# Attention scores over 96 rows of the array: both batches' rows interleaved in one operand, single buffers and another order of the work

**Profile.** The page is one execution under the profiler, slowest core; times in us unless marked ns, Lnnn a source line. Parts: engine busy times, 40 slices in busy tenths (PEclk is TensorE's granted clock), DMA queues, the critical chain, the costliest instruction groups (busy, mean ns, idle before and its releaser), DMA issues.

```text
span 1033.4 us, 21197 instructions
## 1 busy us (share of the span) xinstructions
PE 910.6 (88%) x7882; PEld 688.9 (67%) x7882; DVE 755.9 (73%) x1167; ACT 684.6 (66%) x995; POOL 550.7 (53%) x362
## 2 busy tenths in 40 slices
PE   1556799899999899999988999999998999999996
PEld 0333467677776577777766777777776777777776
DVE  4677558777777677777887777778777777876645
ACT  1134477677776666777777677767776677776674
POOL 4333355656565365566554556656655666663233
PEclk8656689999999799999999999999999999999999
DMA  4825555566666446666655566666665666665120
GB/s 144 127 44 86 93 99 105 100 121 121 112 111 105 94 92 116 117 100 114 122 106 101 106 115 111 109 108 122 116 114 98 113 115 126 113 108 95 41 57 31
DMA packets 123478, 106.72 MB, mean 103 GB/s; under 512 B 22000, under 2 KB 123120, under 8 KB 123376
## 3 DMA queue, kind: packets, MB, share of 16 engines
q1 hardware_dynamic: 123376, 105.37, 56.2%
HBM read 36.11 MB, written 8.91 MB: 44 GB/s over the span
## 4 chain that ended last, share of the span: by engine, by line
PE 74%; DVE 11%; ACT 5%; DMA 3%; issue 3%; SPq 3%; POOL 1%; DVEq 0%; ACTq 0%; POOLq 0%
PE y_bank L858 17%; PE u_bank L820 13%; PE score_banks L803 10%; PE max_banks L787 8%; PE ga L844 7%; PE gb L844 7%; DVE mx L626 4%; ACT probs L498 4%; PE ga L745 3%; DVE cnt L592 3%; PE ga L721 3%; PE ga L754 3%; PE gb L721 2%; PE ga L764 2%; DMA sums<-usb 1%
## 5 line engine op out<-in xcount | busy, mean ns | idle before, releaser
L626 DVE TENSOR_REDUCE mx<-max_banks 128x4 f32<-128x1024 f32 x256 | 313.2, 1223 | 100.4 <-PE max_banks L787 100.0
L498 ACT ACTIVATE probs<-score_banks 128x1024 f32<-128x1024 f32 x256 | 262.4, 1025 | 118.1 <-PE score_banks L803 109.1
L373 POOL TENSOR_TENSOR hid_lo<-hidden,hid_hi 128x512 fp32r<-128x512 f32 x128 | 175.7, 1381 | 96.7 <-ACT hid_hi L432 96.5
L803 PE MATMUL score_banks<-stack 50*128 50x256 f32 x1024 | 133.5, 341 | 44.6 <-ACT probs L498 40.6
L858 PE MATMUL y_bank<-wproj_hi,hid_hi 128*128 128x256 f32 x512 | 162.3, 317 | 0.4 <-POOL hid_lo L373 0.4
L820 PE MATMUL u_bank<-probs,vp 128*32 128x256 f32 x2048 | 151.7, 429 | 0.1
L787 PE MATMUL max_banks<-stack 48*128 48x256 f32 x1024 | 125.7, 326 | 29.4 <-DVE mx L626 28.5
L803 PEld LDWEIGHTS score_banks<-stack 50*128 50x128 f32 x1024 | 80.7, 195 | 99.2 <-ACT probs L498 73.3
L858 PE MATMUL y_bank<-wproj_hi,hid_lo 128*128 128x256 f32 x512 | 143.8, 281 | 0.0
L858 PE MATMUL y_bank<-wproj_lo,hid_hi 128*128 128x256 f32 x512 | 143.5, 280 | 0.0
L639 DVE TENSOR_TENSOR turned<-qk,sin_sb 32x1024 f32<-32x1024 f32 x64 | 100.3, 1567 | 35.9 <-ACT qk L450 25.3
(11 more groups left out here) (92 smaller groups left out, 1766.8 us busy)
## 6 DMA issues: line engine op xcount, KB each, us to landing
stack<-parts SPq DMA_DIRECT2D x192, 256.0 KB, 6.6
xa<-in_x SPq DMA_DIRECT2D x32, 256.0 KB, 3.0
ca<-in_ctx SPq DMA_DIRECT2D x32, 256.0 KB, 2.9
xr<-in_x SPq DMA_DIRECT2D x32, 256.0 KB, 2.8
oc<-usb SPq DMA_DIRECT2D x128, 64.0 KB, 2.5
rec<-scratch SPq DMA_DIRECT2D x128, 64.0 KB, 2.3
out<-fo SPq DMA_DIRECT2D x32, 256.0 KB, 2.1
stack<-mparts SPq DMA_DIRECT2D x128, 8.0 KB
```

Of the source, the lines that this page charges most:

```text
L373: nc.gpsimd.tensor_tensor(hid_lo[:, f, :, :], hid[f % 2], hid_hi[:, f, :, :].bitcast(F32), ALU.subtract).then_inc(lo_done, 1)
L498: nc.scalar.activation(probs[:, 2 * (h % 4):2 * (h % 4) + 2, :, :], score_banks[:, :, :].rearrange("p b (n t) -> p b n t", n=2), ACT.Exp, ...
L626: nc.vector.tensor_reduce(mx[u.par][:, :, :, h], max_banks[:, :, :].rearrange("p b (n t) -> p n b t", n=2), AX.X, ALU.max, negate=True).th ...
L803: last = nc.tensor.matmul(score_banks[:, b, half * T:(half + 1) * T], k[rows, half * 128:half * 128 + 128], q[rows, :], start=True, stop=True)
```

**Old kernel.**

- measured, median of 3: 1041.5 us (1040.64 to 1051.83)
- the profiled execution: its own time: 1035.17 us
- its span: 1033.4 us
- mean granted TensorE clock: 0.935
- TensorE busy, matmuls (PE): 910.6 us, 88%
- VectorE busy (DVE): 755.9 us, 73%
- ScalarE busy (ACT): 684.6 us, 66%
- GpSimd busy (POOL): 550.7 us, 53%
- DMA traffic: 106.72 MB, mean 103 GB/s

**Reference program.**

```python
def attention(x, c, Wq, bq, Wk, bk, Wv, bv, Wo, bo):        # x, c: (64, 128, 256)
    q = rope(split_heads(Wq @ x + bq))                      # (64, 8 heads, 256 positions, 16)
    k = rope(split_heads(Wk @ c + bk))
    v = split_heads(Wv @ c + bv)
    p = softmax(q @ k.T / sqrt(16), axis=-1)
    return Wo @ merge_heads(p @ v) + bo

def ffn(x, W_fc, W_proj):                                   # 256 -> 1024 -> 256
    y = square(relu(x @ W_fc.T)) @ W_proj.T
    mem, count = 0, 0
    for _ in range(5):
        mem = 0.9 * mem + y - (mem > 1)
        count += mem > 1
    return count / 5

x = x + tanh(g_xattn[0]) * attention(layernorm(x), ctx, ...)
x = x + tanh(g_ffn[0]) * ffn(layernorm(x), W_fc, W_proj)
```

**Modification.** The two batches' rows are interleaved in one operand of 96 rows. k is held once for both batches. q is held twice, once per batch, with zeros in the rows of the other batch. Each score matmul thus runs over 96 rows (98 with the maximum), where before it ran over 48 (50) in one half of the array. The number of matmuls stays. The zeros and the ones are written once at the start, by DMA from a small tile. The stacking of a unit takes 12 DMAs in place of 6, for the same bytes.

Several tiles have one buffer in place of two or share memory (qk, the rotated part in place, xh, xl, relu with hid, the raw weights under other tiles). The waits for the shared PSUM banks ga and gb follow whoever held the bank last. The slots of all steps are new, and the first and last four units have offsets of their own. The split of the weights is cut into pieces on ScalarE and GpSimd, each with a slot.

```diff
-KROWS = 3 * D
+KROWS = NB * 3 * D
...
-    "q": [46], "k": [47], "v": [47], "max": [69, 72, 76, 79, 87, 91, 100, 107], "turn_max": [107],
-    "score": [65, 70, 74, 78, 84, 90, 91, 96], "v_product": [76, 88, 101, 103], "wo": [107],
-    "turn": [51], "fc": [59, 63, 69, 72], "proj": [83, 90, 107, 109, 111, 117, 117, 117],
-    "q_out": [13], "k_out": [15], "v_out": [17], "ctx_high": [72], "xn_high": [71],
-    "exp": [24, 29, 37, 37, 38, 43, 54, 58], "u_out": [45, 68], "xh": [17],
-    "relu": [20, 28, 57, 63], "square": [21, 28, 67, 74], "high": [23, 38, 67, 75], "y_out": [18],
-    "ctx_low": [54], "rs1": [31], "scaled": [14], "rope": [28], "gated": [43], "x2": [71],
-    "low": [29, 30, 63, 63], "stats1": [52], "norm1": [61], "xn_low": [70], "turned": [16, 17],
-    "take_max": [26, 30, 34, 36, 43, 56, 58, 65], "max_parts": [73], "recip": [18], "stats2": [9],
-    "inverse2": [59], "xl": [16], "count": [19, 26, 29, 33, 37, 46], "load_x": [27],
-    "load_ctx": [46], "load_residual": [23], "stack": [56], "stack_max": [61], "move_sums": [6],
-    "move_v": [12], "put_sums": [22], "spread_sums": [43], "store": [53], "high_qk": [37],
-    "low_qk": [30],
+    "q": [15], "k": [18], "v": [32], "max": [44, 49, 53, 58, 64, 69, 77, 83], "turn_max": [87],
+    "score": [47, 49, 52, 55, 61, 67, 72, 79], "v_product": [54, 65, 86, 86], "wo": [86],
+    "turn": [41], "fc": [46, 48, 50, 60], "proj": [71, 73, 90, 94, 100, 103, 107, 107],
+    "q_out": [4], "k_out": [6], "v_out": [9], "ctx_high": [35], "xn_high": [21],
+    "exp": [27, 30, 35, 41, 48, 54, 57, 65], "u_out": [54, 70], "xh": [17],
+    "relu": [25, 30, 51, 54], "square": [33, 40, 61, 64], "high": [36, 45, 64, 67], "y_out": [21],
+    "ctx_low": [49], "rs1": [17], "scaled": [36], "rope": [44], "gated": [65], "x2": [86],
+    "low": [56, 58, 84, 84], "stats1": [7], "norm1": [29], "xn_low": [52], "turned": [31, 33],
+    "take_max": [41, 49, 55, 57, 62, 64, 71, 72], "max_parts": [90], "recip": [48], "stats2": [64],
+    "inverse2": [80], "xl": [33], "count": [44, 45, 50, 53, 56, 60], "load_x": [0],
+    "load_ctx": [28], "load_residual": [57], "stack": [75], "stack_max": [80], "move_sums": [38],
+    "move_v": [46], "put_sums": [55], "spread_sums": [59], "store": [62], "high_qk": [42],
+    "low_qk": [70], "means": [141], "centre": [223, 229],
+    "weight_high": [18, 18, 19, 19, 19, 27, 50, 56],
+    "weight_low": [103, 120, 121, 125, 125, 126, 144, 153],
...
+def take(eng, held, sem, value):
+
+
+    if held:
+        wait(eng, *held)
+    held[:] = sem, value
...
+EDGE = 4
+FIRST = {
+    "q": (0, 27, 27, 11), "k": (-5, 0, 2, 6), "v": (-48, -8, 10, -4), "max": (8, -1, 0, 0),
...
+LAST = {
+    "q": (30, 1, 14, 0), "k": (-2, -2, -12, -4), "v": (1, -13, 0, -17), "max": (1, 0, 1, 13),
...
+def place(k, ahead, step, n):
+
+
+    slot = (k - ahead) * SLOTS + SCHEDULE[step][n]
+    if k < EDGE and step in FIRST:
+        slot += FIRST[step][k]
+    if k >= UNITS - EDGE and step in LAST:
+        slot += LAST[step][k - UNITS + EDGE]
+    return slot
+
+
+def due(i, s, ahead, step, n=0):
+
+    k = i + ahead - SCHEDULE[step][n] // SLOTS
+    for k in (k, *range(EDGE), *range(UNITS - EDGE, UNITS)):
+        if 0 <= k < UNITS and place(k, ahead, step, n) == i * SLOTS + s:
+            return Unit(k)
+    return None
...
+        fill = sb("fill", [128, T], F32R)
 
 
         xa, xr = two("xa", [128, NB, T]), two("xr", [128, NB, T])
-        x2, fo = two("x2", [128, NB, T]), two("fo", [128, NB, T])
+        rows = sb("rows", [128, 4, NB, T])
+        x2, fo = [rows[:, 0, :, :], rows[:, 1, :, :]], [rows[:, 2, :, :], rows[:, 3, :, :]]
+
+        wfc_sb = rows[:, :, :, :].rearrange("p a b t -> p (a b t)").rearrange("p (n f) -> p n f", n=2)
...
-        qk = two("qk", [128, 2, W])
-        turned = sb("turned", [H * ROT, 2, W])
-        scaled = sb("scaled", [H * ROT, 2, W])
-        parts = sb("parts", [128, 4, W], F32R)
-        stack = two("stack", [128, H, 2, T], F32R)
+        qk = sb("qk", [128, 2 * NB, T])
+        turned = sb("turned", [H * ROT, 2 * NB, T])
+        parts = sb("parts", [128, 4 * NB, T], F32R)
+        stack = two("stack", [128, H, NB + 1, T], F32R)
         vp = two("vp", [128, 2 * NB, H, 2 * D])
         mx = two("mx", [128, 2, NB, H])
         mparts = sb("mparts", [ITEMS, MROWS, T], F32R)
         probs = sb("probs", [128, 8, 2, T])
 
-        wfc_sb = probs[:, 0:4, :, :].rearrange("p a n t -> p (a n t)").rearrange("p (n f) -> p n f", n=2)
         usb = sb("usb", [128, GROUPS, T])
         oc, rec = sb("oc", [128, W]), sb("rec", [128, W])
         sums, rsums = sb("sums", [128, 8 * W // 128]), sb("rsums", [128, 8 * W // 128])
-        on = sb("on", [128, W])
-        xh, xl = two("xh", [128, 2, NB * C], F32R), two("xl", [128, 2, NB * C], F32R)
-        hidden = sb("hidden", [128, 8, NB * C])
-        relu, hid = [hidden[:, 0:2, :], hidden[:, 2:4, :]], [hidden[:, 4:6, :], hidden[:, 6:8, :]]
-
-        wproj_sb = hidden[:, :, 0:T]
+        xh, xl = sb("xh", [128, 2, NB * C], F32R), sb("xl", [128, 2, NB * C], F32R)
+        hidden = sb("hidden", [128, 4, NB * C])
+        relu = hid = [hidden[:, 0:2, :], hidden[:, 2:4, :]]
+
         hid_hi, hid_lo = (sb(n, [128, FCH, 2, NB * C], F32R) for n in ("hid_hi", "hid_lo"))
-        y_sb = sb("y_sb", [128, W])
-        cnt = two("cnt", [128, W])
+        late = sb("late", [128, 4, W])
+        on, y_sb, cnt = late[:, 0, :], late[:, 1, :], [late[:, 2, :], late[:, 3, :]]
+
+        wproj_sb = late[:, :, :].rearrange("p a w -> p (a w)").rearrange("p (n t) -> p n t", t=T)
...
-                ALU.mult).then_inc(scaled_done, 1)
+            wait(eng, turned_done, u.count(2, 2))
+            arith.tensor_tensor(qk[0:H * ROT, :, :], qk[0:H * ROT, :, :],
+                                cos_sb[:, :].unsqueeze(1).to_broadcast([H * ROT, 2 * NB, T]),
+                                ALU.mult).then_inc(scaled_done, 1)
 
         def rotate_qk(eng, arith, u):
             wait(eng, scaled_done, u.count(1, 1))
-            wait(eng, turned_done, u.count(2, 2))
-            arith.tensor_tensor(qk[u.par][0:H * ROT, :, :], scaled[:, :, :], turned[:, :, :],
+            arith.tensor_tensor(qk[0:H * ROT, :, :], qk[0:H * ROT, :, :], turned[:, :, :],
                                 ALU.add).then_inc(rope_done, 1)
 
         def low_qk(eng, arith, u):
             wait(eng, hi_qk_done, u.count(1, 1))
-            arith.tensor_tensor(parts[:, 1:4:2, :], qk[u.par][:, :, :], parts[:, 0:4:2, :].bitcast(F32),
+            arith.tensor_tensor(parts[:, 4:8, :], qk[:, :, :], parts[:, 0:4, :].bitcast(F32),
                                 ALU.subtract).then_inc(lo_qk_done, 1)
...
+                    sp.wait_ge(s_const, 2)
+                    for p in range(2):
+                        for first, rows, slot in ((0, KROWS, 0), (0, KROWS, 2), (KROWS, MROWS, 1)):
+                            sp.dma_start(stack[p][first:first + rows, :, slot, :].bitcast(F32),
+                                         fill[first:first + rows, :].unsqueeze(1).to_broadcast([rows, H, T]
+                                                                                               ).bitcast(F32)
+                                         ).then_inc(s_fill, 16)
+                    sp.dma_start(wfc_sb, wfc.rearrange("(n p) f -> p n f", p=128)).then_inc(s_wfc, 16)
+                    sp.dma_start(wproj_sb, wproj.rearrange("(n p) f -> p n f", p=128)).then_inc(s_wproj, 16)
 
             def stack_parts(u):
 
                 wait(sp, lo_qk_done, u.count(1, 1))
+                if u.k < 2:
+                    sp.wait_ge(s_fill, 96)
                 wait(sp, score_mm, u.count(PAIRS, -PAIRS))
                 for n, (qp, kp) in enumerate(zip(Q_PARTS, K_PARTS)):
                     for b in range(NB):
-                        first = HALF * b + n
-                        sp.dma_start(stack[u.par][first:HALF * b + KROWS:3, :, :, :].bitcast(F32),
-                                     parts[:, qp:kp + 3:2 + kp - qp, b * T:(b + 1) * T].bitcast(F32)
-                                     ).then_inc(stacked[u.par], 16)
-
-            def body(at):
+                        for slot, part in ((2 * b, 2 * b + 4 * qp), (1, 2 * b + 4 * kp + 1)):
+                            sp.dma_start(stack[u.par][NB * n + b:KROWS:3 * NB, :, slot, :].bitcast(F32),
+                                         parts[:, part, :].bitcast(F32)).then_inc(stacked[u.par], 16)
...
-                                row = HALF * b + KROWS + n
-                                sp.dma_start(stack[u.par][row:row + 1, :, 0, :].bitcast(F32),
+                                sp.dma_start(stack[u.par][KROWS + n:KROWS + n + 1, :, 2 * b, :].bitcast(F32),
                                              mparts[H * b:H * b + H, n, :].bitcast(F32)
...
+            def weight_low(n):
+                wait(pool, weight_hi, n + 1)
+                if n < 4:
+                    cols = slice(n % 2 * 512, n % 2 * 512 + 512)
```

(152 more changed lines are left out.)

211 lines of the change are left out of this document (118 added, 93 removed).

**After the run.** Run time went up by 5.9%.

The changed kernel takes 1107.7 us (median of 4, 1098.17 to 1111.54) where the kernel before takes 1046.7 us beside it: a ratio of 1.059, 95% interval 1.047 to 1.071. It is slower by 61 us. The profiled executions took 1111.5 us and, before, 1035.2 us.

A forecast was written before the change was run, and what follows sets the result against it. The prediction took TensorE to bound the middle of the run, 95% busy. From 1041 us it took 20 for score groups and 18 at the start, giving 1003 us, range 965 to 1040.

The forecast's parts named there:

- TensorE bounds the middle of the run, so its pace decides: Middle of the run: TensorE's matmuls busy 371 of 390 us, 95%, so the change counts by TensorE's pace.
- A group of four falls to four plain matmuls, and the switches go: Score groups on TensorE: four full-array matmuls, 4 x 0.12 = 0.47 us; both switches, 0.10 us each, should go.
- 0.06 us a group is saved: Score groups: lone 0.63 to 0.47 us, dense-pair one 0.43 to 0.47; halfway 0.06, about 1 us a unit, 20 us counted.
- The overlap of the halves: Rival, score groups: halves work simultaneously, 0.33 to 0.47 us, no switch back, 67 us more, 1090 us; slower given 0.11.
- Six further DMA issues hide in a unit's 29 us: DMA issues, each unit: six more should hide in 29 us, as the engines they bind have a quarter free.
- 18 us are saved at the start: Start: ScalarE stands 18 us behind VectorE's weight split; pieces on ScalarE and GpSimd and edge units' own order save 18.
- Single buffers and the order cost nothing: Each unit: the single buffers should hide in its 29 us; first and last units' own order counted within 18 us saved.

The follow-up runs named there:

- run 50: No label: "in this run 50 us were lost" means the kernel before with only score matmuls widened to rows 0 to 95 (97): 1089.95 us against 1040.14.

**Why the prediction was wrong.**

It said 1003 us (965 to 1040), faster by 4%. The changed kernel takes 1107.7 us against 1046.7, a ratio of 1.059.

The work goes in 32 units of two batches. A unit has 16 score groups of four matmuls each, 8 for the maxima and 8 for the exponentials, and its operand, the stack, is put together by DMAs.

The main cause is two costs of the same operand, which add for the most part. First, TensorE lost the overlap of the array's two halves. With only the rows of the score matmuls widened to 96 the kernel before rose from 1040.1 to 1090.0 us. Second, the stack takes twelve DMAs a unit in place of six. With those alone it rose to 1083.9 us, and with both, still in the old order, from 1038.1 to 1121.6 us (1.083). The rest of the change (order, buffers, and the interleaved rows, 0 to 95 with the two batches in turn) then takes some of it back, down to 1.059.

Step by step:

- **TensorE bounds the middle of the run, so its pace decides: right before the change, not after it.** Its matmuls have 74% of the chain that ended last before, and 34% after, though they are still busy for 93% of 390 us. All but 4 us of the difference between the two spans does lie between the first and the last score matmul.
- **A group of four falls to four plain matmuls, and the switches go: right in part.** 122 groups of the changed kernel take 0.48 us, four times the plain 0.12, with nothing extra on entering and leaving. In 170 others one step of 0.20 to 0.22 us stays, and they take 0.56 to 0.58 us. The other matmuls of a unit fell from 21.2 to 20.2 us. The Trainium skill, page "TensorEngine Tiling (Array Packing)", section "Key Properties", says that a change of the tiling mode drains the engine. By that rule the extra 0.10 us should stay wherever matmuls over 48 and over 128 rows alternate, and vanish with 96 rows. The traces agree in the step behind a group, 0.22 us before and 0.12 after. No run here tells why the longer steps stay in some 170 groups; 73 of these stand beside the products of the probabilities, which have 32 columns.
- **A group costs 0.43 or 0.63 us with its switches before and 0.47 after, so 0.06 us a group is saved: this is the step that failed.** Over dense groups (two in a row) and lone ones that sum holds 0.09 us more for the group itself, 1.4 us a unit, and 0.15 us less for switches, 2.4 us a unit. Both were mis-sized. The groups of 0.43 us hold an extra step of 0.10 us that does not belong to the half-array form: they became mostly groups of 0.57 us, and dense ones went from 0.34 to 0.48 us at best. On average, with the stretches of low clock, a group rose from 0.40 to 0.59 us. For 16 groups that is 3.0 us a unit, and the switches gave back 1.0 us. The sum was +2 us a unit, and it was booked as -1.
- **The overlap of the halves was named as the way to the other side, with 1090 us, and slower was given 0.11: the mechanism was right, and the chance too low.** That the rows alone measured 1090.0 us is luck: the rival's sum had 67 us more for the overlap, no switch back and 18 us saved at the start, and in this run 50 us were lost, with 1.0 us a unit of switches back. When all score matmuls of the kernel before were put in one half, groups went from 0.34 to 0.57 us and the kernel to 1162.7 us, so the short groups came from the second half. Arithmetic on the trace before could have told it: four matmuls at the plain pace are 4 x 0.118 = 0.47 us, and the next work started 0.33 us after the group did. The same section of the Trainium skill says that different tiles can run matmuls in parallel; the traces agree, with starts within 0.02 us of each other.
- **Six further DMA issues hide in a unit's 29 us, since the engines have a quarter of it free: wrong.** The engine that issues them is SyncE, whose load stands in no row of the busy table. In the kernel before, its stack takes 4.13 us of the queue, and with twelve DMAs 7.75 us. The free share of an engine does not help, since the issues stand in a loop: a unit's last scores free the buffer, SyncE issues the stack, then the maxima and the sums, VectorE waits for the sums, and TensorE for VectorE. SyncE's queue went from 3 to 36% of the chain that ended last. The changed kernel with six DMAs of the same bytes came to a ratio of 1.037 in place of 1.059, about 22 us less. That the time to issue does it, and not the number of DMAs, is read from that chain. A run that was to part the two, with half of the DMAs issued by ScalarE, could not: it took 1164.8 us, because ScalarE issued late and stood still for 4.15 us a unit.
- **18 us are saved at the start: wrong.** The 18 us for which ScalarE waited for VectorE's split of the weights are gone, but the first score matmul comes at 67.9 us in place of 64.9. The fills of the stack are now issued ahead of the first loads, and VectorE waits 15.5 us in all for the first x.
- **Single buffers and the order cost nothing: right only with the new operand.** Put on the new operand, the rest of the change gains: 1.083 to 1.059 with twelve DMAs, 1.048 to 1.037 with six. The interleaved rows have a part in that, and no run tells it from the order's. With the old halves the same order and buffers cost 1.059, because TensorE waits 2.5 us a unit for stacks that land 7.4 us after issue, where DMAs of the same size into the interleaved rows take 5.2. Which of the two, order or buffers, does this was not tried apart.

Putting the halves back in the changed kernel gave 1112.6 us, no gain. An undo inside a kernel whose order is fitted to the new form measures form and order together; only the same part done alone in the old kernel gave its own price.

**What to carry to other kernels.**

Take a group's length from start to the next start, and compare it with the number of its matmuls times the plain pace: a group that is shorter has overlap in it, and widening its rows to the full array gives that up. Count a design's DMAs in the issuing queue's own timeline, where 0.6 us each add up in order, however few bytes they move, and ask what stands behind them in that queue. Where a change has parts, put each alone into the old kernel, and take each out of the new one: with an order fitted to one form the two answers differ.

**What the runs showed of the hardware.**

- Matmuls over 48 or 50 rows in the two halves of the array overlap. They start in twos, within 0.02 us of each other, and four take 0.34 us, against 0.57 us for the same four in one half: 0.23 us is two plain steps of 0.12. It does not need strict alternation: with two in one half and then two in the other a dense group stayed at 0.34 us.
- What keeps a group of two halves from half the time is one extra of 0.10 us. It stays in the group that is all in one half, 0.57 us, and is gone in the groups over 96 rows that take 0.48 us.
- For equal bytes, stacking DMAs into every sixth row of rows 0 to 95 land earlier than into every third row of a half: in the changed kernel with twelve DMAs of 128 KB 2.4 us, and 4.4 us with the halves put back; the queue's packets take 37.7% against 51.6% of the span. No run here shows why.
- An idle stretch of 2.69 us was followed by matmuls at 0.21 us, the 1.2 GHz level, for about 6 us. That short wait cost more than its length.
- Issuing a stacking DMA of 128 KB takes SyncE mostly 0.60 to 0.63 us, a quarter of its 2.4 us to landing. The Trainium skill, page "DMA: Bandwidth & Descriptors", section "Issuing engines are not separate DMA queues", calls the sequencer's time to initiate a DMA usually small beside the DMA itself. For one DMA that holds here; for 12 in a row, 7.75 us, it does not.
